# Front attention block: queries and x through the first MLP matrix as three products of high and low parts, with a ring of eight exponential tiles

### What does this kernel compute?

```python
def _L0_xattn_ref(x, source, ...):
    q = conv1(x, to_q_w, to_q_b)                       # (b, 128, 512)
    k = conv1(source, to_k_w, to_k_b)
    v = k
    k = einsum('bdm,mk->bdk', k, proj_k)
    v = einsum('bdm,mk->bdk', v, proj_k)
    ...                                                # heads: qh, kh, vh
    scores = einsum('bdhn,bdhk->bhnk', qh, kh) / DH ** 0.5
    prob = softmax(scores)
    msg = einsum('bhnk,bdhk->bdhn', prob, vh).reshape(b, D, N)
    msg = conv1(msg, merge_w, merge_b)
    h = concatenate([x, msg], axis=1)
    h = relu(batchnorm(conv1(h, mlp_w1, mlp_b1)))
    return conv1(h, mlp_w2, mlp_b2)
```

### Which lines change?

Normalised x is no longer kept for all items. Each item's normalised tile goes to a passing place (three tiles of the ring for items 0 to 2, one tile of its own for the later items); ScalarE copies it into the one-pass type (the high part), GpSimd subtracts that from it (the low part), and a ring of four pairs holds them. The two weights are split in the same way once. The queries of items 2 to 7 and all products of x with the first MLP matrix become three one-pass products each. The ring of exponential tiles has eight places in place of twelve, and the waits of the exponentials follow.

```diff
-    HL, J, LAG, DEPTH = 4, 16, 4, 12
+    HL, J, LAG, DEPTH = 4, 16, 4, 8
...
+    def xt(b):
+        return s.PT[:, 4 + b, :] if b < 3 else s.xt[:, :]
+
+    def three(to, high, low, x_high, x_low, start, stop):
+        nc.tensor.matmul(to, high, x_high, start=start, stop=False)
+        nc.tensor.matmul(to, low, x_high, start=False, stop=False)
+        return nc.tensor.matmul(to, high, x_low, start=False, stop=stop)
...
     def pe_queries(pe, b, p):
-        pe.wait_ge(xn_made, b + 1)
+        if b < 2:
+            pe.wait_ge(xn_made, b + 1)
+        else:
+            pe.wait_ge(xl_done, b + 1)
+            pe.wait_ge(wl_done, 2)
...
-        nc.tensor.matmul(ps[:, q_bank(b), :], s.wq0, s.XN[:, b, :], start=True, stop=True).then_inc(q_ready, 1)
+        if b < 2:
+            nc.tensor.matmul(ps[:, q_bank(b), :], s.wq0, xt(b), start=True, stop=True).then_inc(q_ready, 1)
+        else:
+            three(ps[:, q_bank(b), :], wqH, wqL, s.XH[:, b % 4, :], s.XL[:, b % 4, :], True, True).then_inc(q_ready, 1)
...
     def pe_mlp_x(pe, b, h):
...
-        nc.tensor.matmul(ps[:, tail_bank(b, h), :], s.w1x0[:, h * P:(h + 1) * P], s.XN[:, b, :], start=True, stop=False)
+        cols = slice(h * P, (h + 1) * P)
+        three(ps[:, tail_bank(b, h), :], w1xH[:, cols], w1xL[:, cols], s.XH[:, b % 4, :], s.XL[:, b % 4, :], True, False)
...
     def act_exp(act, b, j):
         act.wait_ge(t_ready, b * J + j + 1)
         if j == 0 and has_before(b, 1):
+            act.wait_ge(pv_done, b * HL - 1)
+        elif j == 4:
             act.wait_ge(pv_done, b * HL)
-        elif j == 12:
-            act.wait_ge(pv_done, b * HL + 1)
+            if b == 0:
+                act.wait_ge(xl_done, 3)
+        elif j in (8, 12):
+            act.wait_ge(pv_done, b * HL + j // 4 - 1)
...
+    def act_split_x(act, b):
+        act.wait_ge(xn_made, b + 1)
+        if b >= 4:
+            act.wait_ge(h_ready, 2 * (b - 3))
+        nc.scalar.activation(s.XH[:, b % 4, :], xt(b), ACT.Copy).then_inc(xh_done, 1)
+
+    def pool_split_x(pool, b):
+        pool.wait_ge(xh_done, b + 1)
+        nc.gpsimd.tensor_tensor(s.XL[:, b % 4, :], xt(b), s.XH[:, b % 4, :].bitcast(F32), ALU.subtract).then_inc(xl_done, 1)
+
+    def act_split_weights(act):
+        act.wait_ge(late_in, LATE)
+        nc.scalar.activation(wqH, s.wq0, ACT.Copy).then_inc(wh_done, 1)
+        nc.scalar.activation(w1xH, s.w1x0, ACT.Copy).then_inc(wh_done, 1)
...
         @block.gpsimd
...
+            pool_split_x(pool, 0)
+            pool_split_x(pool, 1)
+            pool_split_weights(pool)
             pool_rstd(pool, 2, 3)
+            pool_split_x(pool, 2)
             pool_rstd(pool, 3, NB)
             for b in range(NB):
                 side.pool(pool, b, b % 2)
+                if b + 3 < NB:
+                    pool_split_x(pool, b + 3)
...
         @block.scalar
...
+            act_split_x(act, 0)
+            act_split_x(act, 1)
+            act_split_weights(act)
             act_context(act, 2, 4)
             act_max_rows(act, 0, 0)
             act_context(act, 6, 2)
+            act_split_x(act, 2)
...
                     elif j == 6 and has_before(b, 1):
                         act_relu(act, b - 1, 0)
+                    elif j == 9 and has_after(b, 3):
+                        act_split_x(act, b + 3)
...
         @block.vector
...
                     if j == 6 and has_after(b, 3):
-                        nc.vector.tensor_scalar(s.XN[:, b + 3, :], ...).then_inc(xn_made, 1)
+                        if b:
+                            dve.wait_ge(xl_done, b + 3)
+                        nc.vector.tensor_scalar(xt(b + 3), ...).then_inc(xn_made, 1)
```

More of the change, by code:

```diff
@@ L566, in channel_attention @@
                                  "den_done", "pv_done", "rden_done", "msg_done"))
+    xh_done, xl_done, wh_done, wl_done = (sem("l0_" + n) for n in ("xh_done", "xl_done", "wh_done", "wl_done"))
     h_ready, relu_done, o_ready, res_done = (sem("l0_" + n) for n in ("h_ready", "relu_done", "o_ready", "res_done"))
@@ L579, in channel_attention @@
     kh_rest, kl_rest = kh_rest.bitcast(F32R), kl_rest.bitcast(F32R)
+    wqH, wqL, w1xH, w1xL = (s.splits[:, a:b] for a, b in ((0, 128), (128, 256), (256, 512), (512, 768)))
     LAST = (0, 1, 2)
+    def xt(b):
[4 more added lines that the diff above has]
+        return nc.tensor.matmul(to, high, x_low, start=False, stop=stop)
     def q_bank(b):
@@ L794, in dve_layernorm @@
         for b in range(first, last):
-            nc.vector.tensor_scalar(s.XN[:, b, :], s.X[:, b, :], s.mv[:, b, 0:1], s.rstd[:, b, :], ALU.subtract, ALU.mult).then_inc(xn_made, 1)
+            nc.vector.tensor_scalar(xt(b), s.X[:, b, :], s.mv[:, b, 0:1], s.rstd[:, b, :], ALU.subtract, ALU.mult).then_inc(xn_made, 1)
     def pool_rstd(pool, first, last):
@@ L842, in dve_normalise, with pool_split_weights @@
             nc.vector.tensor_tensor(s.msg[:, part], ps[:, PV, part], s.rden[:, part], ALU.mult).then_inc(msg_done, 1)
+    def act_split_x(act, b):
[10 more added lines that the diff above has]
+        nc.scalar.activation(w1xH, s.w1x0, ACT.Copy).then_inc(wh_done, 1)
+    def pool_split_weights(pool):
+        pool.wait_ge(wh_done, 2)
+        nc.gpsimd.tensor_tensor(wqL, s.wq0, wqH.bitcast(F32), ALU.subtract).then_inc(wl_done, 1)
+        nc.gpsimd.tensor_tensor(w1xL, s.w1x0, w1xH.bitcast(F32), ALU.subtract).then_inc(wl_done, 1)
     def dve_add(dve, b):
@@ L1121, in slot @@
                     if j == 6 and has_after(b, 3):
-                        nc.vector.tensor_scalar(s.XN[:, b + 3, :], s.X[:, b + 3, :], s.mv[:, b + 3, 0:1], s.rstd[:, b + 3, :], ALU.subtract, ALU.mult).then_inc(xn_made, 1)
+                        if b:
+                            dve.wait_ge(xl_done, b + 3)
+                        nc.vector.tensor_scalar(xt(b + 3), s.X[:, b + 3, :], s.mv[:, b + 3, 0:1], s.rstd[:, b + 3, :], ALU.subtract, ALU.mult).then_inc(xn_made, 1)
             for b in range(NB):
@@ L2328, in build @@
             s.VS = sb("VS0", [P, NB, P])
-            s.PT = sb("PT0", [P, 12, 512])
+            s.PT = sb("PT0", [P, 8, 512])
             s.mx, s.m8 = sb("mx0", [P, 4, 4, 4]), sb("m80", [P, 4, 4, 2, 4], BF16)
@@ L2332, in build @@
             s.neg = sb("neg4", [P, 4, 4 * P])
-            s.XN = sb("XN", [P, NB, D])
+            s.XH, s.XL, s.xt = sb("XH0", [P, 4, D], F32R), sb("XL0", [P, 4, D], F32R), sb("xt0", [P, D])
+            s.splits = sb("splits0", [P, 768], F32R)
             s.wq0, s.wk0, s.wm0 = (sb(n, [P, P])[:] for n in ("wq0", "wk0", "wm0"))
```

### What does the profiler show before the change?

One profiled execution on the slowest core, in us unless ns is written; L12 is line 12 of the kernel. 1 busy time (PEld: TensorE's weight loads), 2 busy tenths in 40 slices (PEclk: granted clock), 3 DMA queues, 4 the chain that ended last, 5 costly groups with the idle time before them and its releaser, 6 DMA issues. The chain is left out here.

```text
span 1002.4 us, 12728 instructions
## 1 busy us (share of the span) xinstructions
PE 887.3 (89%) x4196; PEld 573.1 (57%) x4196; DVE 579.4 (58%) x1002; ACT 337.4 (34%) x556; POOL 236.2 (24%) x330
## 2 busy tenths in 40 slices
PE   7889999996599999899999869957999998599778
PEld 6634444432488888788864436446666664255544
DVE  4767777643789998655630173444566666445542
ACT  2556666661332223243211324001233323221220
POOL 3544444400221221122100020021111111123242
PEclk8989999998599999999998999978999999899789
DMA  8684444101313222243181000004211110000001
GB/s 242 202 302 158 159 158 158 32 1 37 136 44 109 101 84 84 64 168 105 42 335 48 0 1 1 0 22 139 54 43 43 43 50 24 0 1 0 1 11 73
DMA packets 36659, 82.01 MB, mean 82 GB/s; under 512 B 6850, under 2 KB 16964, under 8 KB 33764
## 3 DMA queue, kind: packets, MB, share of 16 engines
q1 hardware_dynamic: 34000, 78.16, 23.6%
q10 hardware_dynamic: 2612, 3.26, 1.0%
HBM read 65.54 MB, written 2.10 MB: 67 GB/s over the span
## 5 line engine op out<-in xcount | busy, mean ns | idle before, releaser
L823 DVE TENSOR_REDUCE mx<-ps 128x4 f32<-128x512 f32 x128 | 84.3, 686 | 41.4 <-PE ps L672 40.6
L1162 POOL TENSOR_TENSOR RW<-RW,RB 128x1024 f32<-128x1024 f32 (+1 forms) x28 | 54.5, 1945 | 187.3 <-DMA RB<-in_base 187.3
L772 ACT ACTIVATE PT<-ps 128x512 f32<-128x512 f32 x128 | 73.1, 597 | 49.3 <-PE ps L693 48.8
L1192 PE MATMUL ps<-XH,WH 128*128 128x512 f32 x224 | 70.3, 396 | 5.7 <-DVE WLO L1182 5.7
L518 POOL TENSOR_TENSOR var_eps<-mmv,eps 128x1 f32<-128x1 f32 x48 | 11.2, 232 | 255.0 <-DVE mmv L474 255.0
L527 DVE TENSOR_SCALAR xn<-X,mean,rstd 128x512 f32<-128x512 f32 (+1 forms) x48 | 28.5, 604 | 73.9 <-PEq L1375 58.0
L1173 ACT ACTIVATE WH<-RB 128x1024 fp32r<-128x1024 f32 (+1 forms) x28 | 23.7, 846 | 137.9 <-DVE RB L1179 107.0
L1192 PE MATMUL ps<-XLO,WH 128*128 128x512 f32 x224 | 69.9, 393 | 0.0
L1192 PE MATMUL ps<-XH,WLO 128*128 128x512 f32 x224 | 69.9, 393 | 0.0
L693 PE MATMUL ps<-Q,KB 128*128 128x512 f32 x128 | 65.1, 528 | 4.4 <-ACT Q L776 2.3
L672 PE MATMUL ps<-KB,Q 96*128 96x512 f32 x128 | 57.3, 464 | 11.1 <-DVE mx L823 7.3
(11 more groups left out here) (296 smaller groups left out, 1915.0 us busy)
## 6 DMA issues: line engine op xcount, KB each, us to landing
SW<-in_w SPq DMA_DIRECT2D x7, 1536.0 KB, 6.5
SB<-in_base SPq DMA_DIRECT2D x7, 1536.0 KB, 9.9
Q<-QH SPq DMA_DIRECT2D x124, 64.0 KB, 2.0
RW<-in_w SPq DMA_DIRECT2D x14, 512.0 KB, 3.7
RB<-in_base SPq DMA_DIRECT2D x14, 512.0 KB, 4.5
Q<-QL SPq DMA_DIRECT2D x62, 64.0 KB, 2.0
RW<-in_w SPq DMA_DIRECT2D x14, 256.0 KB, 2.9
RB<-in_base SPq DMA_DIRECT2D x14, 256.0 KB, 3.3
```

Of the source, the lines that this page charges most:

```text
L772: nc.scalar.activation(s.PT[:, j % DEPTH, :], ps[:, 2 + j % 2, :], ACT.Exp, scale=SCALE).then_inc(exp_done, 1)
L823: nc.vector.tensor_reduce(s.mx[:, q, g, 0:HL], ps[:, j % 2, :].rearrange("p (h k) -> p h k", h=HL), AX.X, ALU.max).then_inc(s_taken, 1)
L1162: nc.gpsimd.tensor_tensor(part(s.RW, first, p), part(s.RW, first, p), part(s.RB, first, p), ALU.subtract).then_inc(diff_done, 1)
L1192: last = nc.tensor.matmul(ps[:, 4 * p + 2 * m + h, :], w[:, p, m, c * P:(c + 1) * P], x[:, c, 4 * h:4 * h + 4, :].rearrange("p b t -> p (b ...
```

### What were the times without the change?

| what | value |
|---|---|
| median of 3 runs | 1005.46 us (1005.4 to 1006.99) |
| the profiled execution's own time | 1004.41 us |
| its span in the profile | 1002.4 us |
| TensorE busy, whole span | 887.3 us (89%) |
| slots of the front block, 67 to 235 us: TensorE busy | 158.63 of 168.00 us, granted clock 1.00 |
| the same stretch: VectorE, ScalarE, GpSimd busy | 112.65, 105.98, 70.56 us |
| x through the first MLP matrix (L720), 16 products | 17.5 us busy |
| queries (L631), 8 products | 9.1 us busy |

### Did it help?

Run time went up by 0.83%.

| kernel | median us | runs | ratio to before (95% interval) |
|---|---|---|---|
| before | 1005.43 | 4 (1004.27 to 1006.99) | |
| changed | 1013.79 | 4 (1013.25 to 1014.54) | 1.0083 (1.0065 to 1.0100) |

The change made the kernel 8.4 us slower. The profiled execution took 1013.62 us with a span of 1011.6 us.

The account below looks back on a forecast made before the run. The matrix engine was taken to set the front block's pace at full clock, so shorter products and new waits go straight to the end: 1005.46 - 3.7 + 6.2 + 1.0 + 1.2 = 1010.2, said as 1010 us, range 1004 to 1014.

Parts of the forecast that it names:

- the ring of eight tiles: Front block, ahead of turned score 14: exponential 12 waits for message group 1, 0.77 us in each of eight slots, 6.2 us.
- The single exponential in the wait: Between the end of message group 1 and turned score 14: one exponential on ScalarE, 0.6 us.
- the two hand-overs between the engines: In the same wait ahead of turned score 14: two hand-overs, estimated at 0.1 us together.
- The strongest way to the other side: Later in the slot, slack behind VectorE's maxima and the row-maximum hand-over absorbs the wait: about 1002 us; chance of faster 0.14.
- The gain of the products: Front block: 22 full-precision products become three one-pass products each, saving 0.17 us each, 3.7 us in all.
- The split on ScalarE: After exponential 9, item b+3's high part holds exponential 10 and turned score 12 by about 0.2 us in five slots, 1 us.
- the small term for the start: Start of front block: item 2's queries wait for layernorm, split and subtraction, first slot's split waits longer; 1.2 us together.

### Why was the prediction right, and where it was short?

The time fell within the range, just under its upper end of 1014 us, and on the side that was forecast, but the loss was 8.4 us where 4.5 us had been said. The mechanism forecast for the loss is the one that the runs show. No two large errors cancelled: the misses of more than half a microsecond all made the loss larger than forecast. A slot is the work for one item; a turned score is a product on TensorE that ScalarE makes into one tile of exponentials; a message group reads four of these tiles.

**The main cause is the ring of eight tiles.** With eight tiles exponential 12 writes over a tile that message group 1 reads; TensorE issues that group directly ahead of turned score 14, which needs exponential 12. So TensorE finishes the group, waits while ScalarE runs one exponential, and only then goes on. The prediction said that turned score 14 starts 0.77 us later for this in each of eight slots, 6.2 us. In the changed kernel TensorE stands still for 0.78 us in each of slots 1 to 7, and turned score 14 starts 1.84 us after the start of the group, for 1.00 us before: 0.84 us. In slot 0 it is 1.19 us, with 1.13 us of standing still, some 0.35 us more than the ring alone cost there; no run shows why. That makes 7.1 us for the 6.2 us forecast. The single exponential in the wait was read rightly, 0.60 us in the rows; the two hand-overs between the engines, put at 0.1 us, are the other 0.18 us of the 0.78 us. The Trainium skill, "ScalarE: Activation LUTs", section "What ACT_TABLE_LOAD costs", gives 186 ns plus 0.833 ns an element for an instruction with immediate scale and bias, an estimate of 0.61 us for 512; the trace agrees with its 0.60 us.

Three runs show the cause. With the ring of eight alone, and none of the new products, the kernel took 1011.46 us against 1005.58 us, ratio 1.0052 (1.0035 to 1.0070). With the new products and the ring of twelve put back it took 1005.48 us, ratio 0.9996 (0.9983 to 1.0009). With the message group moved one step earlier, eight tiles kept, slots 1 to 7 shrank by 3.1 us.

**Nothing absorbed the wait.** The strongest way to the other side was that the row maxima of VectorE leave slack later in the slot which swallows the wait, so that the time ends at about 1002 us. They do not: the later wait of TensorE for a maximum is 0.40 us before and after, since the maxima behind turned score 14 start 0.78 us after it in both kernels (155.73 us for 154.95 us, 161.40 us for 160.62 us). In slots 1 to 7 the ring alone cost 6.19 us (170.24 for 164.05 us), 0.88 us a slot.

**The gain of the products was right in size.** The forecast was 0.17 us each. The rows show 0.68 us for three one-pass products where the single one took 0.86 us, a gain of 0.18 us. Of the 22 products that were replaced 19 stand in slots 1 to 7: 19 times 0.17 us, less four of the holds of 0.2 us that the next paragraph tells of, is 2.4 us by the forecast's prices. With the products alone slots 1 to 7 took 161.70 us for 164.05 us: 2.35 us saved. The Trainium skill, "FP8 and Floating Point Precision", section "TensorE Precision Notes", has true FP32 take four passes through the array; the rows agree roughly, with 0.86 us for the single product and 0.23 us for a pass, 3.7 times.

**The split on ScalarE** was to hold turned score 12 by 0.2 us in five slots. It did, by 0.12 to 0.17 us: after the denominator group at 131.74 us the turned score starts 1.12 us later, where 1.00 us was the pace without a split.

```profile
131.74 1.07 PE L722 MATMUL ps<-PT,ones 128*32 128x512 f32 x8
132.86 0.50 PE L712 MATMUL ps<-Q,KB 128*128 128x512 f32 x1
```

**What fell short is the small term for the start, and the end that the sum left out.** The start of the front block was put at 1.2 us, for waits alone. From its first turned score to slot 1, slot 0 took 35.13 us for 31.60 us, 3.5 us more, of which 1.19 us are the ring's; some 2.3 us remain, against 1.2 us forecast. TensorE waited for the first split of x as forecast, 0.36 us, and 0.22 us more for the exponentials that this split held (0.68 us for 0.46 us), but the clock then stood at half, the lower of its two levels (1.2 of 2.4 GHz), which the prediction had not priced. TensorE in stretches (start and end, length, then busy time and instructions of TensorE, its weight loads, VectorE, ScalarE and GpSimd, then the granted clock, the DMA share and GB/s), before and then changed:

```profile
36.00:38.00 2.00, 1.54 (x6) 0.68 (x5) 0.00 (x0) 1.68 (x3) 0.00 (x0) 1.00 1.06 367
38.00:40.00 2.00, 2.00 (x7) 1.00 (x6) 1.85 (x3) 1.28 (x2) 0.00 (x0) 1.00 0.29 108
40.00:42.00 2.00, 2.00 (x10) 1.45 (x8) 2.00 (x9) 1.39 (x3) 0.07 (x1) 1.00 0.01 3
```

```profile
36.00:38.00 2.00, 0.95 (x4) 0.21 (x2) 0.00 (x0) 1.90 (x5) 1.27 (x1) 0.91 1.03 288
38.00:40.00 2.00, 2.00 (x5) 1.62 (x6) 0.00 (x0) 0.25 (x1) 0.00 (x0) 0.50 0.67 225
40.00:42.00 2.00, 2.00 (x6) 0.90 (x4) 1.50 (x3) 1.18 (x2) 0.00 (x0) 0.74 0.08 29
```

In the 2 us in which the clock began to fall TensorE was busy for 0.95 us; before, it had been busy for 1.54 us there and kept its clock. The first three one-pass products took 1.44 us at half clock (37.98 to 39.42 us) and a keys product behind them 1.45 us (39.85 to 41.30 us), where before 0.86 us was the pace. With message group 1 moved one step earlier the clock stayed at 1.00 here, although the split and its two waits were there (0.68 and 0.37 us). So the fall is not certain to come with the split, and that trace prices it: from the first of the three products to the first score behind them passed 4.41 us in the changed kernel and 3.00 us there, for the same instructions, 1.4 us. First the changed kernel, then the one with the group moved:

```profile
37.98 0.80 PE L590 MATMUL ps<-XH,splits 128*128 128x512 f32 x1 [0.36 <-POOL XL L876]
...
42.39 0.40 PE L691 MATMUL ps<-KB,Q 96*128 96x512 f32 x1
```

```profile
36.83 0.50 PE L590 MATMUL ps<-XH,splits 128*128 128x512 f32 x1 [0.37 <-POOL XL L876]
...
39.83 0.39 PE L691 MATMUL ps<-KB,Q 96*128 96x512 f32 x1
```

The two waits and the clock are 2.0 us of the 2.3 us. With item 2's queries as a single product again, and its split later, the clock stayed at 1.00 too and slot 0 took 32.38 us, 2.75 us less than in the changed kernel.

**The end** was not in the sum at all: 1.87 us went between the last MLP and the next block, because the output product of item 7 ran at half clock (its start and length before, then changed):

```profile
241.03 1.98 PE L732 MATMUL ps<-H,w 128*128 128x512 f32 x4 [0.87 <-ACT H L782]
```

```profile
248.48 3.78 PE L752 MATMUL ps<-H,w 128*128 128x512 f32 x4 [0.87 <-ACT H L806]
```

In both kernels the clock had fallen to half in the waits ahead. Before, it was back in time (0.51 from 238 to 240 us, 1.00 from 240 us); in the changed kernel it stood at 0.50 from 244 to 252 us. It was late in each of the four traces with the new products, and in time in the two without. But with the last item's products put back in the single form it was late all the same, so why it comes back late is open: it is not the form of the last products, and no run here settles what it is.

The products alone thus gain 2.35 us in slots 1 to 7 and lose 2.1 us in slot 0 and 1.47 us at the end, by one trace of each kernel, so that nothing of the gain is left: 1005.48 us against 1005.58 us. How far the loss at the start and the ring's loss add is not settled to better than about a microsecond. Taking the ring back gained 8.3 us and adding the ring alone lost 5.9 us; slots 1 to 7 account for 6.1 and 6.2 us of these and slot 0 for 1.4 and 0.7 us. Executions of one kernel differ too: with the products alone, ten had spans from 1000.9 us, at a mean granted clock of 0.943, to 1005.6 us, at 0.933.

### What carries over to other kernels?

That the consumer keeps up on average does not make a smaller ring of buffers free. Look for the one place where the producer's next tile waits for a group that stands, in the program order of the engine that needs that tile, directly ahead of its use. There the wait is a full round trip between the engines in every repetition, here 0.78 us. The distance in that program order sets its price as well as the number of tiles: with eight tiles still, moving the group one step earlier left 0.28 us of it. And when a change shortens the work of TensorE or gives it new waits, read the granted clock of the stretches at the ends of a block, where TensorE has idle time, before the gain is summed from full-clock rows: here half clock cost 1.4 us at the start and 1.8 us at the end.

### What did the runs show of the hardware that was not expected?

- Three one-pass products of 128 x 128 by 128 x 512 passed TensorE in 0.68 us at full clock and in 1.44 us at half clock, so a fall of the clock for one product of this kind takes back what four of them gain (0.18 us each).
- A round trip from TensorE through one 0.60 us exponential and back cost 0.78 us of standing still in each of slots 1 to 7, with either kind of product.
- The granted clock in short stretches with idle time differs between kernels with the same instructions there: from 38 to 40 us it was 0.50 in two of the kernels that split item 2's queries and 1.00 in the third.
